# Order of the last four score units in both attention layers of a two-block transformer kernel

## Chip, cores and metric

The kernel runs on the 8 cores of one Trainium2 chip. The batch has 8 rows of 512 tokens with 128 features; each core computes one row, with all weights, and the cores don't talk to each other. The metric is the device time in microseconds of the slowest core, as a median over runs.

## What is computed

x goes through six residual layers: a ReLU MLP, an attention with latent keys and values, the same MLP, a gated MLP whose inputs and weights are rounded to FP4 blocks, an attention with 16 heads of 8 dimensions and a decay table, and the gated MLP again. The reference, cut to the two attentions that the change touches:

```python
# layer 1 of the kernel: latent attention, H = 16 heads of 64, latent width 32
q = einsum('bld,dhk->blhk', x, Wq);  latent = einsum('bld,dc->blc', x, Wkv_down)
k = einsum('blc,chk->blhk', latent, Wk_up);  v = einsum('blc,chk->blhk', latent, Wv_up)
attn = softmax(where(causal, einsum('bqhd,bkhd->bhqk', q, k) / 8, -inf))
out = einsum('bqhd,hdo->bqo', einsum('bhqk,bkhd->bqhd', attn, v), Wout)
# layer 4 of the kernel: 16 heads of 8
att = softmax(where(causal, q @ k.T / sqrt(8), -inf)) * decay_weight_matrix(T)
out = (att @ v) @ W_proj
```

## The kernel before

All six layers lie in one program of hand-written instruction streams, one for each engine, which meet at semaphores (`s.nat`, `s.mx`, `s.ex`, `s.pt`, `s.by_act`, `s.by_dve`, `s.inv`, `s.rx`, `s.bc`, `s.pv`). Nothing is scheduled by a tool: the order of each engine is the order in which its Python function issues.

**Units.** Both attentions use one set of functions (`att_tensor`, `att_scalar`, `att_vector`, with `latent` true for layer 1). The 16 heads are 4 groups of 4; a group has two pairs of heads; a pair has five *units*, so there are 40 units, numbered 0 to 39, and the last group has units 30 to 39. Since the mask is causal, a pair needs 10 blocks of 128 x 128 scores for each of its two heads, and `NAT_PIECES` packs these into five PSUM banks of 512 columns (banks 0 to 4, one for each unit of the pair). Units 3 and 4 of a pair are the last row tile of the one and of the other head, with four blocks each.

**What is done to a unit.** TensorE writes the scores and the mask (`natural`, L458 and L467). VectorE takes negated row maxima (`top`): once for unit 0 (L732), once for units 1 and 2 together (L735, L736), once for units 3 and 4 together (L738, 1024 columns). ScalarE takes exponentials into `probs` (`exps`, L626), each with a sum into `den`; `TOPS` says how many maxima of the pair must be there. TensorE transposes the blocks into bank 5 or 6 in turn (`turn_unit`, L486), five steps behind its scores (`TURN_LAG`). ScalarE (L636) or VectorE (L749 in layer 1, L751 with the decay table as factor in layer 4) copies them to `turned` in SBUF; `turned_by_act` says which. In layer 4, what ScalarE has copied is then multiplied with the decay table by GpSimd (L846). In the text, *turn m* and *copy m* are the transposes and the copy of unit m.

**What is done to a group.** `values(g, a)` (L514) multiplies the turned blocks with the values, for row tiles 0 and 1 (a = 0) and 2 and 3 (a = 1). For the softmax's denominator VectorE takes `1/den` (`inverse`, L757), ScalarE widens it (`widen`, L646), TensorE turns it (`spread`, L524) and ScalarE copies it to `factor` (`copy_spread`, L653); VectorE multiplies (`normalise`, L770). `att_output` (L608) multiplies with the output weights: in layer 1 for groups 0 to 2 ahead (12 matmuls for each half), for group 3 at the end. The residual (L823) and the next layer follow.

**The tail.** The steps run from 0 to 44 (`LAST_STEP` is 45). At step n TensorE issues scores n and turn n - 5. ScalarE issues, at step n, copy n - 3 first (if it is its own) and then exponentials n. VectorE issues copy n - 6, then the maxima. In layer 1 the copies 31, 34, 37 and 39 of the last group are ScalarE's; in layer 4 it has 31 and 33. A turn waits until the copy two units before it has freed its bank. `widen` of the last group stands behind all of ScalarE's copies:

```python
    for n in range(-2, LAST_STEP):
        m = turn_at(n + 2)
        if m is not None and turned_by_act(m, latent):
            copy_turned(m)
        ...
        if 0 <= n < ALL_UNITS:
            exps(n)
    widen(NG - 1)
    copy_spread(NG if latent else 1)
```

Of the kernel before, what the change touches and what calls it, by code (L numbers as in the profile page):

```python
# [12 lines left out]
ALU = mybir.AluOpType  # L13
ACT = mybir.ActivationFunctionType
# [302 lines left out]
LAST_STEP = ALL_UNITS + TURN_LAG  # L317

TOPS = (1, 2, 2, 3, 3)


def turn_at(n):
# [5 lines left out]
def inverse_at(g):  # L328

    if g == NG - 1:  # L330
        return LAST_STEP - 2
    return UNITS * (g + 1) + 3


# [21 lines left out]
def turned_by_act(m, latent):  # L356

    if latent:
        return m % UNITS in (1, 4, 7) or m == ALL_UNITS - 1
    return m % UNITS in (1, 3, 7) and m < ALL_UNITS - 4  # L360


def act_turns(m, latent):
# [33 lines left out]
def turn_source(bank, v, latent):  # L397

    if v == PAIR_UNITS - 1:
        return bank[:, 0:(4 if latent else 2) * P].rearrange("p (h c) -> p h c", h=2)  # L400
    if v < 2 or latent:
        return bank[:, :]
    return bank[:, :].rearrange("p (n c) -> p n c", n=2)
# [24 lines left out]
def att_tensor(pe, k, s, latent, output_weights=None):  # L428
# [40 lines left out]
    def turn_unit(m):  # L469
        pair, v = divmod(m, PAIR_UNITS)  # L470
        g = pair // 2
        out = k.bank[TURNS[m % 2]]
        pe.wait_ge(s.ex, needs_scores(m) + 1)
        if m == 0:

            pe.wait_ge(s.ql if latent else s.v, 2 if latent else 1)
        if latent and m == 1:
            pe.wait_ge(s.v, 1)

        if m >= 2:  # L480
            if turned_by_act(m - 2, latent):
                pe.wait_ge(s.by_act, act_turns(m - 1, latent))
            else:
                pe.wait_ge(s.by_dve, dve_turns(m - 1, latent))
        for n, (h, b) in enumerate(turn_blocks(v, latent)):
            last = pe.transpose(out[:, n * P:(n + 1) * P],  # L486
                                k.probs[:, g % 2, 2 * (pair % 2) + h, b * P:(b + 1) * P], k.ident[:, :])
        last.then_inc(s.pt, 1)
# [70 lines left out]
    for n in range(LAST_STEP):  # L559
        if n < ALL_UNITS:  # L560
            natural(n)
        if latent and n == 1:
            all_values()
        g = project_at(n) if latent else None
        if g is not None:

            pe.wait_ge(s.ql, 1 if g == 2 else 3)
            project(g, VALUES)
        m = turn_at(n)
        if m is not None:  # L570
            turn_unit(m)
        for g in range(NG - 1):
            if latent and n == spread_at(g):
                if g == 0:
                    pe.wait_ge(s.ql, NG)
                spread(g + 1)
            for a in HALVES:
                if n == values_at(g) + a:
                    values(g, a)
        if latent and n in (LAST_STEP - 4, LAST_STEP - 3):  # L580
            att_output(pe, k, s, latent, n - LAST_STEP + 4, range(NG - 1))
        if n == LAST_STEP - 2:
            values(NG - 1, 0)
    spread(NG)
    values(NG - 1, 1)
    for a in HALVES:
        att_output(pe, k, s, latent, a, (NG - 1,) if latent else (0,))
# [27 lines left out]
def att_scalar(act, k, s, latent, before_values=None):  # L615
    def exps(n):
        g, u = divmod(n, UNITS)
        if u == 0 and g >= 2:

            act.wait_ge(s.pt, UNITS * (g - 1))  # L620
            act.wait_ge(s.inv, g - 1)
        act.wait_ge(s.mx, 3 * (n // PAIR_UNITS) + TOPS[u % PAIR_UNITS])
        src = k.bank[u % PAIR_UNITS]
        for h, i, c in NAT_PIECES[u % PAIR_UNITS]:
            head, w, at = 2 * (u // PAIR_UNITS) + h, (i + 1) * P, first_block(i) * P
            last = act.activation(k.probs[:, g % 2, head, at:at + w], src[:, c:c + w], ACT.Exp,  # L626
                                  bias=k.nmax[:, g % 2, i, head:head + 1],
                                  accum_out=k.den[:, g % 2, i, head:head + 1])
        last.then_inc(s.ex, 1)

    def copy_turned(m):
        pair, v = divmod(m, PAIR_UNITS)
        g = pair // 2
        act.wait_ge(s.pt, m + 1)
        wait(act, s.pv, 2 * (g - 1))
        act.activation(turn_places(k.turned[:, g % 2], pair % 2, v, latent),  # L636
                       turn_source(k.bank[TURNS[m % 2]], v, latent), ACT.Copy).then_inc(s.by_act, 1)

    def widen(g):

        w = LD if latent else HD2
        act.wait_ge(s.inv, g + 1)
        if latent:
            wait(act, s.bc, g)
        own = k.rspread[:, :, :, :] if latent else k.rspread[:, :, :, g * HD2:(g + 1) * HD2]
        act.activation(own, k.rden[:, g % 2, :, :].unsqueeze(3).to_broadcast([P, T, G, w]), ACT.Copy)\  # L646
           .then_inc(s.rx, 1)

    def copy_spread(count):
        act.wait_ge(s.bc, count)  # L650
        if latent:
            wait(act, s.yn, count - 1)
        act.activation(k.factor[:, :], k.bank[spread_bank(latent)][:, :], ACT.Copy).then_inc(s.fac, 1)  # L653

    def project(g, bank):
        act.wait_ge(s.q, g + 1)
        wait(act, s.qst[g % 2], 48 * (g // 2))
        if g == 2:
            act.wait_ge(s.qst_second, 48)
        act.activation(k.qpair[:, 2 * (g % 2), :], k.bank[bank][:, :], ACT.Copy).then_inc(s.qh, 1)  # L660

    def project_all(i, done, hi, bank):
        act.wait_ge(done, 1)
        act.activation(k.split[:, i, :], k.bank[bank][:, :], ACT.Copy).then_inc(hi, 1)

    def mask_keys():

        act.wait_ge(s.kin[0], 16 * 3)
        for j in range(ACT_MASKS):
            last = act.activation(k.stack[0:ROWS, j, :], k.kst[0:ROWS, 0, :].bitcast(F32),  # L670
                                  ACT.Copy, scale=k.hmask[0:ROWS, j:j + 1])
        last.then_inc(s.kz, 1)

    def latent_rows():
        act.wait_ge(s.pk, 1)
        act.activation(k.kst[0:ROWS, 0, :], k.bank[LATENT_BANK][0:ROWS, :], ACT.Copy).then_inc(s.kh, 1)

    def all_values():
        bank = k.bank[VALUE_ROWS_BANKS[latent]]
        act.wait_ge(s.vp, 1)  # L680
        if latent:
            act.activation(k.latn[:, :, :].rearrange("p t c -> p (t c)"),
                           bank[:, 0:T * LD], ACT.Copy).then_inc(s.v, 1)
        else:
            values = bank[:, :].rearrange("p (t g h d) -> p g t h d", t=T, g=NG, h=G)
            for g in range(NG):
                last = act.activation(k.v5[:, :, G * g:G * g + G, HD2 * g:HD2 * g + HD2], values[:, g],
                                      ACT.Copy)
            last.then_inc(s.v, 1)

    for a in HALVES:
        turned(act, k, s, a, k.bank[4 + a])
    if latent:
        project(0, PROJECT_BANKS[latent][0])
        latent_rows()
        project(1, PROJECT_BANKS[latent][1])
        before_values()
    else:
        project_all(0, s.pk, s.kh, PROJECT_BANKS[latent][0])
        project_all(2, s.q, s.qh, PROJECT_BANKS[latent][1])  # L700
        all_values()
        act.wait_ge(k.row_masks, 1)
        mask_keys()
    for n in range(-2, LAST_STEP):
        m = turn_at(n + 2)
        if m is not None and turned_by_act(m, latent):
            copy_turned(m)
        g = project_at(n + 2) if latent else None
        if g is not None:
            project(g, VALUES)  # L710
        for g in range(NG - 1):
            if n + 2 == inverse_at(g):
                widen(g)
            if latent and n + 2 == spread_at(g):
                copy_spread(g + 1)
        if 0 <= n < ALL_UNITS:
            exps(n)
        if latent and n == 0:
            all_values()
    widen(NG - 1)  # L720
    copy_spread(NG if latent else 1)


def att_vector(dve, k, s, latent, weights=None):
    def top(n):
# [12 lines left out]
            last = dve.tensor_reduce(own[:, 3, :], k.banks[:, 3:5, :], AX, ALU.max, negate=True)  # L738
        last.then_inc(s.mx, 1)

    def copy_turned(m):
        pair, v = divmod(m, PAIR_UNITS)
        g = pair // 2
        dve.wait_ge(s.pt, m + 1)
        wait(dve, s.pv, 2 * (g - 1))
        out = turn_places(k.turned[:, g % 2], pair % 2, v, latent)
        src = turn_source(k.bank[TURNS[m % 2]], v, latent)
        if latent:
            dve.tensor_copy(out, src).then_inc(s.by_dve, 1)  # L749
        else:  # L750
            dve.tensor_tensor(out, src, decay_places(k, v), ALU.mult).then_inc(s.by_dve, 1)  # L751
# [50 lines left out]
    for n in range(LAST_STEP + 1):  # L802
        m = turn_at(n - 1)
        if m is not None and not turned_by_act(m, latent):
            copy_turned(m)
        if n < ALL_UNITS and n % PAIR_UNITS in (0, 2, 4):
            top(n)
        g = project_at(n - 1) if latent else None
        if g is not None:
# [765 lines left out]
```

## Time and profile before

| | |
|---|---|
| median of 3 runs | 237.29 us (235.46 to 237.51) |
| the profiled execution | 237.14 us |
| its span, slowest core (core 7) | 235.0 us |
| spans of the 8 cores | 231.1 to 235.0 us |
| granted clock, mean over each core's span | 0.943 to 0.978 |
| busy on core 7 | PE 192.1 us, DVE 160.5, ACT 120.7, POOL 65.9 |
| tail of layer 1, last scores to last values | about 82 to 93 us on core 7 |
| tail of layer 4 | about 192 to 200 us on core 7 |

Times in the rows are microseconds from the start of the span of core 7. PE is TensorE's matmuls, PEld its weight loads (which run ahead of the matmuls, so that their starts show when TensorE was let go on), DVE is VectorE, ACT ScalarE, POOL GpSimd. A row's bracket gives the idle time ahead of it and what ended it.

### The profile page before, as it was taken

To read this page: it belongs to the slowest core of one execution; us is meant where nothing else is said; L and a number is where in the kernel's file an instruction comes from. 1 tells how busy PE (TensorE), PEld (TensorE's weight loads), DVE (VectorE), ACT (ScalarE), POOL (GpSimd) and SP (SyncE) were. 2 spreads that over 40 slices of the span, in tenths; PEclk is the share of its full clock that TensorE was granted. 3 is DMA by queue.
4 is the path that set the end of the run, shared out by engine and by line. 5 is a ranking of instruction groups with operands and counts; after the bars stand their busy time and mean duration, and the time that the engine had idled before them with its cause. 6 is when DMAs were issued, how large, how long until landed. Compare 5 with 4: busy or idle time off the path is not lost.

```text
span 235.0 us, 4661 instructions; the slowest of 8 cores (231.1 to 235.0 us)
## 1 busy us (share of the span) xinstructions
PE 192.1 (82%) x1757; PEld 152.9 (65%) x1757; DVE 160.5 (68%) x386; ACT 120.7 (51%) x380; POOL 65.9 (28%) x89
## 2 busy tenths in 40 slices
PE   0796998997897987889776888888888889896964
PEld 0595466675676776678565767766766666874754
DVE  2228678967879652638999532687787955789980
ACT  2243349994979752156211434789696966120211
POOL 3514065000000000323264112794223240132640
PEclk9998699999999999999999799589999999998895
DMA  4664399990000000000000006400000000000001
GB/s 96 169 122 81 68 148 132 133 213 17 3 3 0 4 0 3 0 3 1 0 0 3 0 5 162 103 3 1 3 0 3 1 3 3 0 0 3 0 0 45
DMA packets 8597, 9.01 MB, mean 38 GB/s; under 512 B 1728, under 2 KB 5888, under 8 KB 8576
## 3 DMA queue, kind: packets, MB, share of 16 engines
q1 hardware_dynamic: 7088, 7.41, 17.5%
q10 hardware_dynamic: 1488, 1.31, 2.4%
q8 instruction: 14, 0.23, 0.4%
q14 instruction: 7, 0.06, 0.1%
HBM read 3.74 MB, written 0.26 MB: 17 GB/s over the span
## 4 chain that ended last, share of the span: by engine, by line
PE 44%; DVE 27%; ACT 14%; issue 4%; DMA 4%; POOL 2%; SPq 2%; ACTq 0%; DVEq 0%
PE banks L486 13%; ACT probs L626 9%; PE banks L514 8%; PE banks L458 6%; PE banks L265 3%; DVE arena L1036 3%; DVE arena L1038 3%; DVE nrm L227 3%; PE banks L974 2%; POOL rstd L220 2%; ACT arena L636 2%; DVE arena L1006 2%; PE banks L467 2%; DVE arena L1017 2%; DVE arena L1034 2%
## 5 line engine op out<-in xcount | busy, mean ns | idle before, releaser
L626 ACT ACTIVATE probs<-banks,nmax 128x256 f32<-128x256 f32 (+3 forms) x128 | 65.9, 535 | 6.2 <-DVE nmax L732 3.9
L486 PE MATMUL banks<-ident,probs 128*128 128x128 f32 x304 | 50.0, 286 | 12.4 <-ACT probs L626 10.6
L486 PEld LDWEIGHTS banks<-ident,probs 128*128 128x128 f32 x304 | 34.6, 146 | 18.1 <-ACT probs L626 15.1
L220 POOL TENSOR_TENSOR rstd<-ve,half_neg 128x2 f32<-128x2 f32 x12 | 8.4, 700 | 89.6 <-DVE ve L213 89.6
L189 PEld LDWEIGHTS banks<-ident 128*128 128x128 f32 x250 | 29.4, 193 | 1.2 <-issue 0.4
L189 PE MATMUL banks<-ident 128*128 128x128 f32 x250 | 30.0, 275 | 0.0
L626 ACT ACTIVATION_READ_ACCUMULATOR probs<-banks,nmax 128x1 f32 x128 | 27.5, 215 | 0.0
L636 ACT ACTIVATE arena<-banks 128x512 f32<-128x512 f32 x24 | 14.3, 598 | 19.6 <-PE banks L486 19.2
L735 DVE TENSOR_REDUCE nmax<-banks 128x2 f32<-128x768 f32 x16 | 15.3, 954 | 12.4 <-PE banks L467 12.3
L458 PE MATMUL banks<-stack,qpair 96*128 96x128 f32 (+2 forms) x64 | 21.0, 398 | 2.2 <-ACT probs L626 1.3
L738 DVE TENSOR_REDUCE nmax<-banks 128x2 f32<-128x1024 f32 x16 | 19.4, 1215 | 4.4 <-PE banks L467 4.4
L467 PE MATMUL banks<-mask,ident_b 128*128 128x256 bf16 (+1 forms) x80 | 21.6, 270 | 0.0
L749 DVE COPY arena<-banks 128x512 f32<-128x512 f32 x27 | 18.2, 678 | 4.5 <-PE banks L486 4.3
L249 ACT ACTIVATE nT<-banks 128x256 f32<-128x256 f32 x12 | 4.7, 388 | 31.6 <-PE banks L243 31.5
L458 PE MATMUL banks<-kst,stack 96*128 96x128 f32 (+2 forms) x64 | 20.3, 383 | 0.6 <-DMA stack<-qpair 0.4
L846 POOL TENSOR_TENSOR arena<-arena,decay 128x512 f32<-128x512 f32 x11 | 13.9, 1274 | 23.4 <-ACT arena L636 23.4
L751 DVE TENSOR_TENSOR arena<-banks,decay 128x512 f32<-128x512 f32 (+1 forms) x29 | 17.5, 605 | 1.9 <-PE banks L486 1.6
L732 DVE TENSOR_REDUCE nmax<-banks 128x2 f32<-128x512 f32 x16 | 10.9, 683 | 5.2 <-PE banks L467 5.2
L227 DVE TENSOR_SCALAR nrm<-x,mv,rstd 128x128 f32<-128x128 f32 x24 | 8.5, 456 | 8.7 <-POOL rstd L220 8.6
L458 PEld LDWEIGHTS banks<-stack,qpair 96*128 96x128 f32 x64 | 11.1, 204 | 4.4 <-ACT probs L626 2.1
L467 PEld LDWEIGHTS banks<-mask,ident_b 128*128 128x128 bf16 x80 | 8.0, 100 | 9.1 <-issue 4.9
L951 PE MATMUL banks<-wgu,nT 128*128 128x352 f32 x32 | 12.2, 533 | 1.9 <-ACT nT L249 1.9
(133 smaller groups left out, 326.4 us busy)
## 6 DMA issues: line engine op xcount, KB each, us to landing
stack<-qpair SPq DMA_DIRECT2D x9, 256.0 KB, 7.0
stack<-qpair SPq DMA_DIRECT2D x6, 128.0 KB, 3.4
decay<-in_decay SPq DMA_DIRECT2D x1, 640.0 KB
kst<-split SPq DMA_DIRECT2D x3, 192.0 KB, 3.3
qpair<-split SPq DMA_DIRECT2D x3, 192.0 KB, 3.9
w<-in_L_ffn_W SPq DMA_DIRECT2D x2, 256.0 KB, 5.4
probs<-in_L_attn_Wq ACTq DMA_DIRECT2D x1, 512.0 KB, 5.2
probs<-in_L_attn_Wout ACTq DMA_DIRECT2D x2, 256.0 KB, 6.1
```

Of the source, the lines that this page charges most:

```text
L189: pe.matmul(k.bank[bank][:, 0:P], k.ident[:, :], k.ident[:, :], start=True, stop=True)
L227: last = dve.tensor_scalar(k.nrm[:, t, :], k.x[:, t, :], k.mv[:, t, 0:1], k.rstd[:, t:t + 1], ALU.subtract, ALU.mult)
L458: pe.matmul(out[:, c:c + w], queries(g, j, i), keys(g, j, w), start=(h, i, c) == pieces[0], stop=False)
L467: pe.matmul(diagonal, k.ident_b[:, :], mask, start=False, stop=True).then_inc(s.nat, 1)
L486: last = pe.transpose(out[:, n * P:(n + 1) * P], k.probs[:, g % 2, 2 * (pair % 2) + h, b * P:(b + 1) * P], k.ident[:, :])
L514: last = pe.matmul(out[h * 32:(h + 1) * 32, i * P:(i + 1) * P], val, k.turned[:, g % 2, h, c:c + P], start=first, stop=final)
L626: last = act.activation(k.probs[:, g % 2, head, at:at + w], src[:, c:c + w], ACT.Exp, bias=k.nmax[:, g % 2, i, head:head + 1], accum_out=k ...
L636: act.activation(turn_places(k.turned[:, g % 2], pair % 2, v, latent), turn_source(k.bank[TURNS[m % 2]], v, latent), ACT.Copy).then_inc(s. ...
L735: dve.tensor_reduce(own[:, 2, :], k.banks[:, 1:3, P:4 * P], AX, ALU.max, negate=True)
L738: last = dve.tensor_reduce(own[:, 3, :], k.banks[:, 3:5, :], AX, ALU.max, negate=True)
L749: dve.tensor_copy(out, src).then_inc(s.by_dve, 1)
L751: dve.tensor_tensor(out, src, decay_places(k, v), ALU.mult).then_inc(s.by_dve, 1)
```

## The change

It touches the last four units (`TAIL` is 36) of both attention layers, and nothing ahead of them.

- ScalarE: for n from 36 to 39, exponentials n are issued ahead of copy n - 3. So exponentials 37 now stand ahead of copy 34 in layer 1, and exponentials 36 ahead of copy 33 in layer 4.
- VectorE: the joint maximum of units 38 and 39 becomes two, one for each head, one at step 38 and one at step 39 (`last_top`). Exponentials 38 wait for the first, exponentials 39 for the second (`LAST_TOPS`).
- The last `inverse` is due one step earlier (`LAST_STEP - 3`). In layer 1 `widen` is issued ahead of copies 37 and 39.
- Turn 39 goes to bank 4, which held the scores of unit 39, instead of bank 6, and no longer waits for copy 37.
- TensorE in layer 1: turns 37, 38 and 39 follow each other, then `spread`, then the second half of the output for groups 0 to 2, then both halves of the values.
- Layer 4: copy 37 goes from VectorE to ScalarE, and its decay to GpSimd.

```diff
 TOPS = (1, 2, 2, 3, 3)
+LAST_TOPS = (1, 2, 2, 3, 4)
+TAIL = ALL_UNITS - 4
+def turn_bank(m):
+    return 4 if m == ALL_UNITS - 1 else TURNS[m % 2]
...
     if g == NG - 1:
-        return LAST_STEP - 2
+        return LAST_STEP - 3
...
-    return m % UNITS in (1, 3, 7) and m < ALL_UNITS - 4
+    return m % UNITS in (1, 3, 7)
...
-        if m >= 2:
+        if 2 <= m < ALL_UNITS - 1:
             if turned_by_act(m - 2, latent):
...
-        if latent and n in (LAST_STEP - 4, LAST_STEP - 3):
-            att_output(pe, k, s, latent, n - LAST_STEP + 4, range(NG - 1))
-        if n == LAST_STEP - 2:
+        if latent and n == LAST_STEP - 4:
+            att_output(pe, k, s, latent, 0, range(NG - 1))
+        if not latent and n == LAST_STEP - 2:
             values(NG - 1, 0)
-    spread(NG)
+    if latent:
+        spread(NG)
+        att_output(pe, k, s, latent, 1, range(NG - 1))
+        values(NG - 1, 0)
+    else:
+        spread(NG)
     values(NG - 1, 1)
...
     for n in range(-2, LAST_STEP):
+        if TAIL <= n < ALL_UNITS:
+            exps(n)
+        if latent and n == ALL_UNITS:
+            widen(NG - 1)
         m = turn_at(n + 2)
         if m is not None and turned_by_act(m, latent):
             copy_turned(m)
...
-        if 0 <= n < ALL_UNITS:
+        if 0 <= n < TAIL:
             exps(n)
...
-    widen(NG - 1)
+    if not latent:
+        widen(NG - 1)
...
+    def last_top(n):
+        h = n - (ALL_UNITS - 2)
+        dve.wait_ge(s.nat, n + 1)
+        last = dve.tensor_reduce(k.nmax[:, (NG - 1) % 2, T - 1, G - 2 + h:G - 1 + h], k.bank[3 + h], AX, ALU.max,
+                                 negate=True)
+        last.then_inc(s.mx, 1)
...
-        if n < ALL_UNITS and n % PAIR_UNITS in (0, 2, 4):
+        if n in (ALL_UNITS - 2, ALL_UNITS - 1):
+            last_top(n)
+        elif n < ALL_UNITS and n % PAIR_UNITS in (0, 2, 4):
             top(n)
```

TensorE, layer 1, from turn 37 to the last values, before. The rows with `ident,probs` are turns, `wvo,yT` is the output of groups 0 to 2, `arena,latn` the values, `ident,rspread` the spread.

```order
L486 MATMUL banks<-ident,probs 128x128 [waits l1_by_dve,l1_ex]
L486 MATMUL banks<-ident,probs 128x128 x3
L608 MATMUL banks<-wvo,yT 128x128 [waits l1_ex,l1_yn]
L608 MATMUL banks<-wvo,yT 128x128 x5
L486 MATMUL banks<-ident,probs 128x128 [waits l1_by_dve,l1_ex]
L486 MATMUL banks<-ident,probs 128x128 x3
L514 MATMUL banks<-arena,latn 32x128 [waits l1_by_act,l1_by_dve]
L514 MATMUL banks<-arena,latn 32x128 x11
L486 MATMUL banks<-ident,probs 128x128 [waits l1_by_act,l1_ex]
L486 MATMUL banks<-ident,probs 128x128 x3
L524 MATMUL banks<-ident,rspread 128x128 [waits l1_yn,l1_rx]
L514 MATMUL banks<-arena,latn 32x128 [waits l1_by_act,l1_by_dve]
```

The same stretch in the changed kernel, whose lines have other numbers.

```order
L494 MATMUL banks<-ident,probs 128x128 [waits l1_by_dve,l1_ex]
L494 MATMUL banks<-ident,probs 128x128 x3
L494 MATMUL banks<-ident,probs 128x128 [waits l1_by_dve,l1_ex]
L494 MATMUL banks<-ident,probs 128x128 x3
L494 MATMUL banks<-ident,probs 128x128 [waits l1_ex]
L494 MATMUL banks<-ident,probs 128x128 x3
L532 MATMUL banks<-ident,rspread 128x128 [waits l1_yn,l1_rx]
L532 MATMUL banks<-ident,rspread 128x128 x3
L621 MATMUL banks<-wvo,yT 128x128 [waits l1_ex,l1_yn]
L621 MATMUL banks<-wvo,yT 128x128 x5
L522 MATMUL banks<-arena,latn 32x128 [waits l1_by_act,l1_by_dve]
L522 MATMUL banks<-arena,latn 32x128 x11
```

The three turns have moved together, the spread is ahead of six output matmuls of each row tile and of both values, and the last turn waits for exponentials alone.

ScalarE, layer 4, the end of the exponentials, before. `probs,den` rows are exponentials (128x128 and 128x384 are one unit), `arena` is a copy of turned blocks, `rspread` is `widen`, `factor` the spread's copy.

```order
L636 ACTIVATE arena<-banks 128x2x256 [waits l4_pv,l4_pt]
L626 ACTIVATE probs,den<-banks,nmax 128x128 [waits l4_mx]
L626 ACTIVATE probs,den<-banks,nmax 128x384
L626 ACTIVATE probs,den<-banks,nmax 128x128 [waits l4_mx]
L626 ACTIVATE probs,den<-banks,nmax 128x384
L626 ACTIVATE probs,den<-banks,nmax 128x512 [waits l4_mx] x2
L646 ACTIVATE rspread<-rden 128x16x8 [waits l4_inv]
L653 ACTIVATE factor<-banks 128x512 [waits l4_bc]
```

The same stretch in the changed kernel.

```order
L640 ACTIVATE probs,den<-banks,nmax 128x128 [waits l4_mx]
L640 ACTIVATE probs,den<-banks,nmax 128x384
L650 ACTIVATE arena<-banks 128x2x256 [waits l4_pv,l4_pt]
L640 ACTIVATE probs,den<-banks,nmax 128x128 [waits l4_mx]
L640 ACTIVATE probs,den<-banks,nmax 128x384
L640 ACTIVATE probs,den<-banks,nmax 128x512 [waits l4_mx] x2
L650 ACTIVATE arena<-banks 128x2x256 [waits l4_pv,l4_pt]
L660 ACTIVATE rspread<-rden 128x16x8 [waits l4_inv]
L667 ACTIVATE factor<-banks 128x512 [waits l4_bc]
```

Copy 33 has moved behind the exponentials of unit 36, and copy 37 has come in behind the last exponentials.

## Rows read from the trace of the kernel before

**Rows 1.** Cores: span and mean granted clock of two cores.
```profile
core 1: 231.1 us, clock 0.978
core 7: 235.0 us, clock 0.944
```

**Rows 2.** Timeline, tail of layer 1: start, duration, engine, line, operation, idle before.
```profile
81.08 0.69 DVE L770 TENSOR_TENSOR yT<-banks,factor 128x512 f32<-128x512 f32 x1 [0.32 <-PE banks L514]
81.21 0.23 PE L467 MATMUL banks<-mask,ident_b 128*128 128x128 bf16 x1
...
81.92 0.69 DVE L749 COPY arena<-banks 128x512 f32<-128x512 f32 x1 [0.16 <-PE banks L486]
...
82.53 1.22 DVE L738 TENSOR_REDUCE nmax<-banks 128x2 f32<-128x1024 f32 x1
82.68 0.60 ACT L636 ACTIVATE arena<-banks 128x512 f32<-128x512 f32 x1 [1.46 <-PE banks L486]
...
84.24 0.42 PEld L486 LDWEIGHTS banks<-ident,probs 128*128 128x128 f32 x4 [1.09 <-ACT probs L626]
...
84.63 1.42 PEld L608 LDWEIGHTS banks<-wvo,yT 128*128 128x128 f32 x12
...
85.56 0.25 DVE L757 RECIPROCAL rden<-den 128x16 f32<-128x16 f32 x1
85.97 0.47 PEld L486 LDWEIGHTS banks<-ident,probs 128*128 128x128 f32 x4
...
89.17 0.42 PEld L486 LDWEIGHTS banks<-ident,probs 128*128 128x128 f32 x4 [0.20 <-issue]
...
89.87 0.60 ACT L636 ACTIVATE arena<-banks 128x512 f32<-128x512 f32 x1 [2.56 <-PE banks L486]
90.36 0.62 ACT L646 ACTIVATE rspread<-rden 128x512 f32<-128x512 f32 x1
91.03 0.42 PEld L524 LDWEIGHTS banks<-ident,rspread 128*128 128x128 f32 x4 [1.44 <-ACT rspread L646]
...
91.62 1.47 PEld L514 LDWEIGHTS banks<-arena,latn 128*32 128x32 f32 x56 [0.17 <-issue]
```

**Rows 3.** Timeline, tail of layer 4.
```profile
190.15 0.41 DVE L736 TENSOR_REDUCE nmax<-banks 128x2 f32<-128x256 f32 x1
...
192.10 0.60 ACT L636 ACTIVATE arena<-banks 128x512 f32<-128x512 f32 x1 [2.05 <-PE banks L486]
...
192.60 0.36 ACT L626 ACTIVATE probs<-banks,nmax 128x128 f32<-128x128 f32 x1
192.78 1.27 POOL L846 TENSOR_TENSOR arena<-arena,decay 128x512 f32<-128x512 f32 x1 [2.96 <-ACT arena L636]
...
193.66 0.42 PEld L486 LDWEIGHTS banks<-ident,probs 128*128 128x128 f32 x4 [1.30 <-ACT probs L626]
...
195.27 1.36 DVE L751 TENSOR_TENSOR arena<-banks,decay 128x512 f32<-128x512 f32 x2 [0.22 <-PE banks L486]
...
196.08 0.42 PEld L486 LDWEIGHTS banks<-ident,probs 128*128 128x128 f32 x4 [0.41 <-ACT probs L626]
...
197.93 0.42 DVE L751 TENSOR_TENSOR arena<-banks,decay 128x256 f32<-128x256 f32 x1 [0.47 <-PE banks L486]
...
198.41 1.25 PEld L514 LDWEIGHTS banks<-arena,v 128*32 128x32 f32 x48 [0.32 <-DVE arena L751]
```

**Rows 4.** Chain that ended last, tail of layer 4: start, length, what.
```profile
192.70 1.83 ACT probs L626 x8
```

**Rows 5.** The page's costliest groups: a maximum over 256 columns for each of two heads.
```profile
L732 DVE TENSOR_REDUCE nmax<-banks 128x2 f32<-128x512 f32 x16 | 10.9, 683 | 5.2 <-PE banks L467 5.2
```

**Rows 6.** Windows of layer 1's tail: length, PE busy (matmuls), granted clock, DMA share, GB/s.
```profile
88.00:92.00 4.00, 2.80 (x53) 1.00 0.00 0
```

**Rows 7.** Chain that ended last, core 4 and then core 7: the kernel's last matmuls.
```profile
229.01 1.62 PE banks L974 x12
...
229.38 2.94 PE banks L974 x12
```

More of the change, by code:

```diff
@@ L471, in turn_unit @@
         g = pair // 2
-        out = k.bank[TURNS[m % 2]]
+        out = k.bank[turn_bank(m)]
         pe.wait_ge(s.ex, needs_scores(m) + 1)
@@ L621, in exps @@
             act.wait_ge(s.inv, g - 1)
-        act.wait_ge(s.mx, 3 * (n // PAIR_UNITS) + TOPS[u % PAIR_UNITS])
+        tops = TOPS if n < ALL_UNITS - PAIR_UNITS else LAST_TOPS
+        act.wait_ge(s.mx, 3 * (n // PAIR_UNITS) + tops[u % PAIR_UNITS])
         src = k.bank[u % PAIR_UNITS]
@@ L636, in copy_turned @@
         act.activation(turn_places(k.turned[:, g % 2], pair % 2, v, latent),
-                       turn_source(k.bank[TURNS[m % 2]], v, latent), ACT.Copy).then_inc(s.by_act, 1)
+                       turn_source(k.bank[turn_bank(m)], v, latent), ACT.Copy).then_inc(s.by_act, 1)
     def widen(g):
@@ L746, in copy_turned @@
         out = turn_places(k.turned[:, g % 2], pair % 2, v, latent)
-        src = turn_source(k.bank[TURNS[m % 2]], v, latent)
+        src = turn_source(k.bank[turn_bank(m)], v, latent)
         if latent:
```

## The prediction

> **What bounds the kernel now.** I read the list of cores first, then the chain that ended last, then the timeline of the two tails on the slowest core. The cores differ by clock and little else: the one with the lowest time has the highest mean clock [rows 1]. The chain goes through both tails without leaving them, mostly on TensorE. So what is taken off a tail comes off the kernel, since everything behind it on the chain starts from it.
>
> Two waits are to be seen. In layer 1, TensorE has issued turn 39 at 89.17 + 0.42 = 89.59 and then sits idle for 1.44 until the spread at 91.03 [rows 2]. The reciprocal was ready at 85.81. The inverse is there; ScalarE stands at copy 39 (89.87, for which it had idled 2.56) and widens only behind it, at 90.36. In layer 4 the chain runs through ScalarE: it idles 2.05 before copy 33 at 192.10 and then has the exponentials of units 36 to 39 in a row, the first two units of which are 1.83 on the chain [rows 3, 4]. TensorE idles 1.30 for the first. Yet the maxima of unit 36 were there at 190.15 + 0.41 = 190.56 [rows 3]: it was the copy in front that held them.
>
> **Part 1, layer 1: exponentials 37 ahead of copy 34.** ScalarE idled 1.46 ahead of copy 34, so from 81.22; the maxima of units 36 and 37 are one count, so exponentials 37 can fill that time (0.92, half of the 1.83 of [rows 4]) and end by 82.2, under the same idle. Copy 34 stays at 82.68 to 83.28, since it waits for its turn. Turn 36 waited for exponentials 37 and came at 84.24 [rows 2]. It now waits for copy 34 (83.28), and stands behind turn 35.
>
> **Part 2, layer 1: maxima by head.** The joint maximum costs 1.22 [rows 2]; one over 512 columns costs 0.68 [rows 5], so the two cost 0.15 more. That is small beside where the first one stands: ahead of `normalise` and copy 33. Scores 38 are complete at 81.21 + 0.23 = 81.44, so it runs from 81.48 to 82.16; `normalise` (0.69) then ends near 82.8 and copy 33 near 83.4, where it ended at 82.61 [rows 2]. What is queued behind it is turn 35, which needs copy 33 (bank 6), and behind that turn 36. Turn 35 starts at about 83.45, turn 36 one turn (0.42) later, at 83.9: gain 0.35 against 84.24, not the 0.9 that copy 34 alone would allow. Bounds: 0.0 if the three VectorE steps don't overlap at their edges, 0.9 if they don't matter. I take 0.35. Later in the queue nothing is late: maximum 39 ends at 84.0, exponentials 38 and 39 at about 84.1 and 84.9, copies 35 and 36 at 84.8 and 85.4, `inverse` at 85.6.
>
> **Part 3, layer 1: the order of TensorE and the early `widen`.** From turn 36 on TensorE's work is the same: turns, 24 output matmuls, spread, values. From 84.24 to 91.62 it lasts 7.38, of which 1.44 is the idle time and 0.20 an issue gap ahead of turn 39, which now follows a turn without one [rows 2]. In the new order turn 37 is at 85.6 (84.24 to 85.97 before is 1.73), turns 38 and 39 at 86.1 and 86.5, the spread at 86.95. `widen` runs from 85.65 to 86.3, so the spread is not held. Copies 37 and 39 by ScalarE end at 86.9 and 87.7, copy 38 by VectorE at 87.3, all under the output matmuls that now stand behind the spread (87.4 to 88.7). The last values start at 91.62 - 1.44 - 0.20 - 0.35 = 89.63. **Gain 2.0**, bounds 1.4 (a part of the idle time comes back as a wait for `rx`, or turn 36 gains nothing) and 2.5.
>
> **Part 4, layer 4: exponentials 36 ahead of copy 33.** Exponentials 36 run from 190.6 to 191.6, in ScalarE's idle time. Copy 33 stays at 192.10, and exponentials 37, 38, 39 take the places of 36, 37, 38: each 0.92 earlier. Their maxima must keep up: before, the joint one was enough. Scores 38 and 39 are complete about when they were, VectorE is free, and the one-head maxima end at about 192.4 and 193.1, ahead of 193.5 and 194.2 when they are wanted. Turn 35 then waits for copy 33 (192.70) and no longer for exponentials; turn 36 comes at about 193.66, where turn 35 came [rows 3]; copy 36 ends at 195.0 (before 195.27 + 0.68 = 195.95), turn 38 comes at 195.15 (before 196.08), values 0, turn 39 and copy 39 follow, and the last values start at 197.48 (before 198.41). **Gain 0.93**, bounds 0.4 and 1.2 (then TensorE itself is the limit).
>
> **Part 5, layer 4: copy 37 to ScalarE, decay to GpSimd.** It takes 0.68 from VectorE [rows 3], which is not late in the tail now. Turn 37 comes at 194.35; ScalarE is at exponentials 39 until 194.9, copies from 195.05 to 195.65, and GpSimd multiplies for 1.27 [rows 3], from 195.73 to 197.0. The last values want it at 197.48: 0.45 to spare, cost nothing. The decay took 1.27 against 0.68 for the same product on VectorE [rows 3]. The Trainium skill's GPSIMD Engine Reference (Performance versus the Vector engine) says that elementwise work on two tensors takes about twice as long there, and to keep it on the Vector engine; the rows agree on the factor. By that rule this part would be a loss, and it is a rival below.
>
> **Bank 4 and the rest.** Turn 39 waited for copy 37; its bank is now free when exponentials 39 end, which turn 38 has waited for anyway: nothing. `normalise` and the output of group 3 follow the last values as before.
>
> **Sum.** 2.0 + 0.93 = 2.9 off the profiled execution of 237.14 us (span 235.0 and 2.1 around it): 234.2. The median shown is 237.29, 0.15 above that execution: 237.3 - 2.9 = 234.4. The mechanism's bounds are 1.8 and 3.7, so 233.6 to 235.5. The clock adds to them: the same twelve last matmuls took 1.62 on core 4 and 2.94 on core 7 [rows 7], 1.32 apart and near a factor of two, as the lower (1.2 GHz) and upper (2.4 GHz) level would have it. One such draw more or less moves the slowest core by 1.3.
>
> **Rivals.** A: VectorE's queue. The first one-head maximum holds copy 33 longer, or holds `inverse`, and layer 1 gains only 1.0: 237.3 - 1.0 - 0.93 = 235.4. For it: in part 2 the three steps leave TensorE no slack. Against: `inverse` has 1.3 to spare before the spread.
>
> B: GpSimd is last in layer 4. With the row's durations the way of block 37 is 0.60 + 1.27 instead of 0.68, 1.19 longer. If that stood on the path, the gain of 0.93 would become a loss of 0.26: 237.3 - 2.0 + 0.26 = 235.6. Decided by whether the decay ends after 197.5. Against: GpSimd has been idle since 194.05.
>
> C: the change doesn't do what it says in layer 1: the spread also waits for `yn` of group 2, or the last values for copies 37 to 39, and the 1.44 of idle time come back there: 237.3 - (2.0 - 1.44) - 0.93 = 235.8. Against: that `normalise` ends at 82.8, and the copies up to 2 us ahead.
>
> D, the other side: the clock falls in the tail of layer 1. There it was granted 1.00 while TensorE was busy 2.80 of 4 us [rows 6]. TensorE's 5.7 us of work from turn 36 to the last values would take 2.94/1.62 = 1.81 times as long at the lower level: 4.7 more, 239.1, slower by 0.8%. It decides from 3.6 us of such work on. For it: other order, other pauses (turns 35 and 36 later behind turn 34). Against: the idle time that could let the clock fall is what goes. The Trainium skill's page TensorE: Matmul & The Clock Gate (What's actually happening) says that the clock is granted by recent activity in windows that run free of the kernel. By it the draws of [rows 7] are dealt anew after any shift of the program; the rows of two cores that do the same work show such a draw.
>
> **How the numbers follow.** Forecast 0.62, A 0.13, B 0.08, C 0.08, D 0.05, other draws of the clock 0.04. The predicted time is the forecast's, 234.4. The range takes the forecast's 233.6 to 235.5 with one draw of the clock, 1.3, mostly above, since a lower draw must favour all eight cores, and reaches A, B and C: 233.0 to 236.2. A measurement of this kernel can tell a change of about 1%, 2.4 us, from none; 2.9 lies only 0.5 beyond it. Faster takes nearly all of the forecast: 0.61. Same takes A, B, C and the rest: 0.34. Slower by over 1% needs D and a lost draw: 0.05.
>
> **What would show it.** Layer 1: no idle time ahead of the spread; turn 36 about 0.35 earlier, held by turn 35 and that by copy 33; the start of the last values 5.75 us behind that of turn 36 (before 7.38). Layer 4: from copy 33 to the start of the last values 5.4 us (before 6.31), with copy 39 as the releaser and not GpSimd. Wrong, if the spread still waits for `widen`, if GpSimd releases the last values, or if both tails are shorter by this much and the total is not.

## The result, and the profile after

The changed kernel takes 235.31 us (median of 4 runs, 233.9 to 235.75) against 237.38 for the kernel before: 2.07 us less, ratio 0.9917 with a 95% interval of 0.9887 to 0.9946. 234.4 was forecast. The time is inside the range and the gain is clear of noise, but it is 0.8% and not the 1.2% of the forecast, and so under the 1% that the prediction set for "faster". Some executions of a kernel lie per cents above the rest, so the ratios here and below leave out every run more than 1.5% above the fastest of its kernel, or with one die's cores at a lower clock and over 1% longer, while medians and means leave out none unless a number of runs is said.

The list of cores of the profiled execution (235.48 us), four of its eight rows:

```profile
core 0: 227.9 us, clock 0.958
...
core 2: 229.0 us, clock 0.955
...
core 4: 233.4 us, clock 0.944
...
core 7: 231.2 us, clock 0.970
```

One core, 4, lies more than 2 us over all others; seven lie at 231.2 or less. The mean of the eight spans is 230.0 us, and 232.8 in the profiled execution of the kernel before: 2.8 less. So nearly the whole forecast is in the mean, and not in the slowest core.

For the tails I use two marks that every kernel has: the weight load of scores 38 and that of the last output matmuls. Before, on core 7 (timeline):

```profile
80.86 0.19 PEld L458 LDWEIGHTS banks<-kst,stack 96*128 96x128 f32 x1 [0.20 <-issue]
...
93.97 0.52 PEld L608 LDWEIGHTS banks<-wvo,yT 128*128 128x128 f32 x4 [0.17 <-DVE yT L770]
...
191.05 0.19 PEld L458 LDWEIGHTS banks<-stack,qpair 96*128 96x128 f32 x1 [0.20 <-issue]
...
200.54 0.97 PEld L608 LDWEIGHTS banks<-wp,yT 128*128 128x128 f32 x8 [0.88 <-DVE yT L770]
```

These are 13.11 us in layer 1 and 9.49 in layer 4. After, on core 4, the tail of layer 1, which answers to [rows 2]:

```profile
82.88 0.19 PEld L466 LDWEIGHTS banks<-kst,stack 96*128 96x128 f32 x1 [0.20 <-issue]
...
83.49 0.69 DVE L764 TENSOR_REDUCE nmax<-banks 128x1 f32<-128x512 f32 x1 [0.72 <-PE banks L475]
...
84.10 0.68 DVE L797 TENSOR_TENSOR yT<-banks,factor 128x512 f32<-128x512 f32 x1
84.69 0.60 ACT L650 ACTIVATE arena<-banks 128x512 f32<-128x512 f32 x1 [0.55 <-PE banks L494]
84.70 0.68 DVE L776 COPY arena<-banks 128x512 f32<-128x512 f32 x1
...
85.52 1.07 PE L494 MATMUL banks<-ident,probs 128*128 128x128 f32 x8 [0.87 <-DVE arena L776]
...
87.40 0.24 DVE L784 RECIPROCAL rden<-den 128x16 f32<-128x16 f32 x1
87.66 1.34 PEld L494 LDWEIGHTS banks<-ident,probs 128*128 128x128 f32 x12
87.67 0.63 ACT L660 ACTIVATE rspread<-rden 128x512 f32<-128x512 f32 x1 [0.89 <-DVE rden L784]
...
88.97 0.47 PEld L532 LDWEIGHTS banks<-ident,rspread 128*128 128x128 f32 x4
...
93.95 0.52 PEld L621 LDWEIGHTS banks<-wvo,yT 128*128 128x128 f32 x4 [0.17 <-DVE yT L797]
```

The spread (88.97) has no idle time ahead of it; `widen` was done 0.67 earlier. The three turns are one row of twelve. Turns 35 and 36 are one row of eight, and what ended TensorE's idle 0.87 ahead of them is VectorE's copy 33 at 84.70, behind `normalise` and the first one-head maximum, in that order. The tail is 93.95 - 82.88 = 11.07: 2.04 shorter. Layer 4, which answers to [rows 3]:

```profile
190.33 0.19 PEld L466 LDWEIGHTS banks<-stack,qpair 96*128 96x128 f32 x1 [0.20 <-issue]
...
191.38 0.60 ACT L650 ACTIVATE arena<-banks 128x512 f32<-128x512 f32 x1 [0.49 <-PE banks L494]
...
192.94 0.42 PEld L494 LDWEIGHTS banks<-ident,probs 128*128 128x128 f32 x4 [0.43 <-ACT probs L640]
...
194.98 1.28 POOL L875 TENSOR_TENSOR arena<-arena,decay 128x512 f32<-128x512 f32 x1 [1.65 <-ACT arena L650]
...
196.78 1.25 PEld L522 LDWEIGHTS banks<-arena,v 128*32 128x32 f32 x48 [0.32 <-DVE arena L778]
...
198.91 0.97 PEld L621 LDWEIGHTS banks<-wp,yT 128*128 128x128 f32 x8 [0.88 <-DVE yT L797]
```

The tail is 8.58, 0.91 shorter. VectorE's copy 39 releases the last values (196.78); GpSimd's decay ended at 196.26. The lengths of both tails are the same on all eight cores within 0.02 us.

From copy 33 to the last values it is 196.78 - 191.38 = 5.40, as forecast. In layer 1 the values are one row, so that the start of the last ones can't be read; from turn 36 (85.49 + 0.43 = 85.92) to the last output it takes 93.95 - 85.92 = 8.03, and 93.97 - 84.24 = 9.73 before: 1.70 less, where the forecast's 7.38 to 5.75 is 1.63.

So the two terms were there in full, 2.04 + 0.91 = 2.95, and the slowest core had only some 2.0 of it. That is what the experiments are about, and which part of the change brings which term.

### The profile page after: what moved, and what is told of

It is laid out like the page before. It is cut to its first block, busy times and chain, and to the rows that moved or that the text cites. A ratio compares the mean times of both kernels' runs of the same rounds, so it can differ in the third digit from the quotient of the medians.

```text
span 233.4 us, 4662 instructions; the slowest of 8 cores (227.9 to 233.4 us)
## 1 busy us (share of the span) xinstructions
PE 192.9 (83%) x1757; PEld 154.6 (66%) x1757; DVE 159.8 (68%) x387; ACT 121.2 (52%) x381; POOL 67.2 (29%) x90
## 2 busy tenths in 40 slices
DMA packets 8597, 9.01 MB, mean 39 GB/s; under 512 B 1728, under 2 KB 5888, under 8 KB 8576
## 4 chain that ended last, share of the span: by engine, by line
PE 44%; DVE 28%; ACT 14%; issue 5%; DMA 4%; POOL 2%; SPq 2%; ACTq 0%; DVEq 0%
PE banks L494 13%; ACT probs L640 8%; PE banks L522 8%; PE banks L466 6%; PE banks L265 3%; DVE arena L1065 3%; DVE arena L1067 3%; DVE nrm L227 3%; POOL rstd L220 2%; DVE arena L1035 2%; PE banks L1003 2%; PE banks L475 2%; DVE arena L1046 2%; ACT arena L650 2%; DVE arena L1063 2%
## 5 line engine op out<-in xcount | busy, mean ns | idle before, releaser
L494 PE MATMUL banks<-ident,probs 128*128 128x128 f32 x304 | 49.4, 286 | 11.5 <-ACT probs L640 7.8
L189 PEld LDWEIGHTS banks<-ident 128*128 128x128 f32 x250 | 30.3, 198 | 1.1 <-issue 0.2
L189 PE MATMUL banks<-ident 128*128 128x128 f32 x250 | 31.0, 281 | 0.0
L650 ACT ACTIVATE arena<-banks 128x512 f32<-128x512 f32 x25 | 15.0, 598 | 14.3 <-PE banks L494 13.7
L466 PE MATMUL banks<-stack,qpair 96*128 96x128 f32 (+2 forms) x64 | 20.5, 390 | 2.3 <-ACT probs L640 1.3
L875 POOL TENSOR_TENSOR arena<-arena,decay 128x512 f32<-128x512 f32 x12 | 15.2, 1281 | 24.1 <-ACT arena L650 24.1
L466 PE MATMUL banks<-kst,stack 96*128 96x128 f32 (+2 forms) x64 | 21.0, 397 | 0.3
L757 DVE TENSOR_REDUCE nmax<-banks 128x2 f32<-128x1024 f32 x14 | 17.0, 1213 | 2.5 <-PE banks L475 2.5
L778 DVE TENSOR_TENSOR arena<-banks,decay 128x512 f32<-128x512 f32 (+1 forms) x28 | 16.8, 601 | 2.0 <-PE banks L494 1.8
```

What stands on the lines that cost most here:

```text
L189: pe.matmul(k.bank[bank][:, 0:P], k.ident[:, :], k.ident[:, :], start=True, stop=True)
L466: pe.matmul(out[:, c:c + w], queries(g, j, i), keys(g, j, w), start=(h, i, c) == pieces[0], stop=False)
L494: last = pe.transpose(out[:, n * P:(n + 1) * P], k.probs[:, g % 2, 2 * (pair % 2) + h, b * P:(b + 1) * P], k.ident[:, :])
```

## The experiments

Tails in us on every core (within 0.02), by the marks above:

| kernel | layer 1 | layer 4 |
|---|---|---|
| before (also e8) | 13.11 | 9.50 |
| changed (also e3) | 11.07 | 8.59 |
| e1, layer 1 only | 11.07 | 9.50 |
| e2, layer 4 only | 13.11 | 8.59 |
| e4, e10, two moves more | 10.55 | 8.20 |
| e5, joint maximum | 10.55 | 9.01 |
| e6, copy 37 on VectorE | 11.07 | 8.59 |
| e7, unit 39 in bank 6 | 11.61 | 8.59 |
| e11, copies first | 11.40 | 9.50 |
| e12, late widen | 12.50 | 8.59 |

**e1 and e2: one layer each.** The whole change, but only in one of the two attentions; every edit asks first which layer it is in:

```diff
+def changed(latent):
+    return latent          # e1; "return not latent" in e2
...
-        if TAIL <= n < ALL_UNITS:
+        if changed(latent) and TAIL <= n < ALL_UNITS:
             exps(n)
```

> Layer 1 as changed, layer 4 as before. The tail of layer 1 is measured from the weight load of scores 38 to that of the last output matmuls: 13.11 us before, 11.07 with the whole change; that of layer 4: 9.49 before, 8.58 with the change. Theory 1 (each tail is shorter by its own amount, and the missing 0.9 us of the total lies in which core draws the slow clock): tail of layer 1 11.07, tail of layer 4 9.49, the mean over the cores' spans 2.0 below that of before, the time 1.2 to 2.4 below. Theory 2 (a shorter tail of layer 1 lets the clock or a queue behind it lose something): tail as in theory 1, but the stretch from there to the scores of layer 4's tail is longer by 0.5 or more in the mean over the cores, and the mean span is only 1.0 to 1.5 below.

> Layer 4 as changed, layer 1 as before. Theory 1: tail of layer 1 13.11, tail of layer 4 8.58, the mean over the cores' spans 0.9 below that of before, the time 0.4 to 1.4 below. Theory 2, for this layer: the stretch behind the tail (layer 5) is longer than before by 0.4 or more in the mean over the cores, and the mean span is within 0.4 of before.

**e3: the changed kernel once more**, in the same series.

> The changed kernel itself, beside the two halves. Theory 1: mean over the cores' spans 2.8 to 3.0 below before, and the sum of what the halves give within 0.3; the time of the slowest core 2.0 to 3.0 below. Theory 2: mean over the cores less than 2.3 below, and less than the halves' sum by 0.5 or more.

Each ran 12 times on one chip, beside 29 runs of the kernel before. From the spans of all cores of all these runs:

| kernel | median time | mean of the cores' spans | slowest core over that mean |
|---|---|---|---|
| before | 236.55 | 232.66 | 1.74 |
| e1 | 235.79 (ratio 0.9957, 0.9932 to 0.9981) | 230.98 | 2.86 |
| e2 | 235.62 (0.9961, 0.9944 to 0.9979) | 231.76 | 1.81 |
| e3 | 234.53 (0.9873, 0.9845 to 0.9902) | 229.85 | 2.45 |

The ratio of e3 rests on seven of its 12 runs, the others on all. The means fall by 1.68, 0.90 and 2.81; such a fall has a standard error of about 0.2. The two halves add up to 2.58, the whole gives 2.81, the tails say 2.04, 0.91 and 2.95. So theory 1 holds for the mean in e2 and e3. In e1 the fall is 0.36 short of the tail, nearly two standard errors, and it lies between what the two theories wanted (2.0 and 1.0 to 1.5); theory 2's other sign, a longer stretch behind the tail, isn't there in the one trace of e1 (95.8 us in the mean of its cores, where two traces of the kernel before have 95.8 and 95.3). Theory 1 also wanted e1's time 1.2 to 2.4 lower, and it is 0.76 lower. Between the mean and the slowest core of a run, 0.7 is lost in e3, 1.1 in e1, and 0.1 in e2.

How sure is the 0.7 of e3? The difference of the mean times, 2.10, has a standard error of 0.42, so 2.9 isn't ruled out by it. The seven runs that the ratio keeps are 1.27% faster, about 3.0 us, and in them the slowest core lies 1.81 over the mean, 0.1 more than before. The five others make the 0.7. In each of these the slowest core is one of the nine, of 96, with a mean granted clock of 0.943 or 0.944. These nine took 233.4 us and all others 229.5; in the runs of the kernel before, the 32 such cores of 232 took 233.5 and the others 232.5. So the cores with that clock stood where they stood before the change, and the others 3.0 lower. What gives a core that clock is not shown.

Where cores differ can be seen in one run of e6, whose cores 0 and 1 stood 0.06 us apart (127.13 and 127.19 on their chains) just ahead of layer 3's last matmuls. The chain on core 0:

```profile
129.39 1.60 PE banks L1003 x12
131.00 2.68 PE banks L189 x24
...
134.94 1.11 PE banks L541 x2
...
145.77 0.66 PE banks L494 x4
```

and on core 1:

```profile
129.81 2.93 PE banks L1003 x12
132.74 3.72 PE banks L189 x24
...
137.52 1.11 PE banks L541 x2
...
148.32 1.03 PE banks L494 x4
```

Their windows there (the last three columns are the granted clock, DMA share, GB/s), core 0 first:

```profile
129.00:136.00 7.00, 6.03 (x44) 5.08 (x44) 2.88 (x15) 3.04 (x8) 1.39 (x2) 1.00 0.00 0
```

```profile
129.00:136.00 7.00, 6.95 (x38) 6.52 (x37) 2.93 (x15) 2.58 (x6) 1.39 (x2) 0.59 0.00 0
```

The same work at 1.00 and at 0.59 of the clock: 2.6 us apart at the projection (L541). From the end of layer 1's tail to the scores of layer 4's, the eight cores of e6 took 93.8 to 97.4 us. The Trainium skill's page TensorE: Matmul & The Clock Gate (What's actually happening) has the clock follow recent activity in windows that don't start with the kernel. Two cores with one program and two clocks fit that, and don't show it by themselves.

**e8: the kernel before once more.** It asks whether the stretch ahead of the change had become slower too.

> The kernel before, for a second trace of it. Tails 13.1 and 9.5 on every core. The stretch ahead of layer 1's tail took 78.4 to 81.0 us by core in its first trace and up to 82.9 in traces of the changed kernels, whose instructions are the same there. If that is a draw and no effect of the change, it reaches 82 or more here on some core; if the change slows it, it stays within 78 to 81.

It reached scores 38 of layer 1 at 78.9 to 82.8 us, by core, and the changed kernel at 78.6 to 82.9 in its first trace. By the test set for it this is a draw, and no effect of the change.

**e9: padded.** A try at the cause of the 0.7, on another chip than e1 to e4.

```diff
     values(NG - 1, 1)
+    if latent:
+        warm(pe, k, 5, 19)
     for a in HALVES:
```

> The changed kernel with 19 more matmuls of the identity into a free bank in layer 1, between the last values and the last output: about 2.0 us of TensorE work that puts layer 1's tail back to its old length (13.1) without its old order. So far the slowest core lies 1.7 and 1.8 us over the mean of the cores where that tail is long (before, e2) and 2.5 to 2.9 where it is short (e1, e3, e4). Theory (the shift of all that follows deals the slow clock of the middle stretch anew, and cores that were late before the tail can now be late again behind it): slowest core over mean 1.6 to 2.0, mean over the cores 231.8, as e2. Rival (it is the new order of the tail, or chance): 2.3 or more.

The size was wrong. The 19 matmuls are 38 rows, two for each, on core 1 in the timeline:

```profile
91.14 4.32 PEld L189 LDWEIGHTS banks<-ident 128*128 128x128 f32 x38 [0.20 <-issue]
95.38 0.97 PEld L623 LDWEIGHTS banks<-wvo,yT 128*128 128x128 f32 x8
```

So the tail did not go back to 13.1; from scores 38 to this output it took 14.62, where the changed kernel takes 10.39 (82.88 to 93.27): 4.2 more. It can't decide between theory and rival: in the three runs that its ratio keeps the slowest core lies 1.89 over the mean, as theory wanted, but with a mean of 235.9 instead of 231.8, and the kernel before lies 2.4 over its mean in the same series.

It was slower than before (240.12 in those three runs; ratio 1.0131, 1.0085 to 1.0178), and by more than was put in. The mean of the cores is 3.5 over the 232.4 of the kernel before in its series (the 8 of 11 runs that its ratio keeps). Up to the first output the tail of layer 1 is 14.62 - 12.43 = 2.19 longer than before (93.29 - 80.86 = 12.43 on core 7), and that of layer 4 is 0.91 shorter, which makes 1.3; some 2.2 came on top. In its profile cores 1, 2 and 7 took 101.1 to 101.5 us from that output to the scores of layer 4's tail, core 4 took 96.5, and the cores of the changed kernel 95.7 to 97.9. Windows of core 1 and core 4 in that stretch (granted clock third from the end):

```profile
152.00:166.00 14.00, 12.69 (x69) 9.86 (x68) 10.96 (x18) 10.63 (x39) 12.26 (x18) 0.71 0.15 34
```

```profile
152.00:166.00 14.00, 12.44 (x120) 9.69 (x124) 11.84 (x19) 13.58 (x49) 12.68 (x18) 1.00 0.04 10
```

So core 1 lost time at a lower clock, 0.71 against 1.00. That the padding is why it drew that clock is not shown.

**e5: the joint maximum back.**

```diff
-        tops = TOPS if n < ALL_UNITS - PAIR_UNITS else LAST_TOPS
+        tops = TOPS
...
-        if n in (ALL_UNITS - 2, ALL_UNITS - 1):
-            last_top(n)
-        elif n < ALL_UNITS and n % PAIR_UNITS in (0, 2, 4):
+        if n < ALL_UNITS and n % PAIR_UNITS in (0, 2, 4):
             top(n)
```

> The changed kernel with the joint maximum of units 38 and 39 back, in both layers (all else as changed). Theory (VectorE's queue holds layer 1: the first one-head maximum stands ahead of normalise and copy 33): copy 33 ends 0.6 us earlier, turn 36 waits for copy 34 only and the tail of layer 1 is shorter, 10.5 us instead of 11.07, although the exponentials of units 38 and 39 come 0.5 later. In layer 4 copies 34 and 36 come 0.34 later, and the tail is 8.9 instead of 8.59. Rival (the maxima by head are what brings the gain of layer 1): tail of layer 1 11.3 or more.

Layer 1's tail is 10.55, shorter by 0.52 than with maxima by head; layer 4's is 9.01, longer by 0.42. Its timeline in layer 1 (core 0):

```profile
83.15 0.69 DVE L776 COPY arena<-banks 128x512 f32<-128x512 f32 x1 [0.16 <-PE banks L494]
...
83.75 1.22 DVE L757 TENSOR_REDUCE nmax<-banks 128x2 f32<-128x1024 f32 x1
83.90 0.60 ACT L650 ACTIVATE arena<-banks 128x512 f32<-128x512 f32 x1 [0.56 <-PE banks L494]
83.95 0.42 PEld L494 LDWEIGHTS banks<-ident,probs 128*128 128x128 f32 x4 [0.33 <-issue]
84.61 0.42 PEld L494 LDWEIGHTS banks<-ident,probs 128*128 128x128 f32 x4 [0.24 <-issue]
```

Copy 33 is ahead of the maximum. Turn 35 follows it at 83.95, and turn 36 at 84.61 follows ScalarE's copy 34, which ends at 84.50. That is rival A's mechanism, in a size between. The maxima by head cost layer 1 half a microsecond and save layer 4 nearly as much.

**e6: copy 37 of layer 4 on VectorE.**

```diff
-    return m % UNITS in (1, 3, 7)
+    return m % UNITS in (1, 3, 7) and m < ALL_UNITS - 4
```

> The changed kernel with copy 37 of layer 4 back on VectorE, with its decay, and nothing on GpSimd for it. Theory (GpSimd had 0.5 us to spare and VectorE idle time in front of copy 38): tail of layer 4 8.6, as with the change; layer 1 11.07. Rival B (GpSimd ends last): tail of layer 4 8.3 or less. A third possibility, that VectorE is now short of time: 8.9 or more.

8.59, as with GpSimd. This part of the change does nothing to the tail.

**e7: unit 39 in bank 6.**

```diff
-    return 4 if m == ALL_UNITS - 1 else TURNS[m % 2]
+    return TURNS[m % 2]
...
-        if 2 <= m < ALL_UNITS - 1:
+        if m >= 2:
```

> The changed kernel with turn 39 in bank 6 again, so that it waits for copy 37. The prediction gave the other bank no value. By the trace of the changed kernel copy 37 of layer 1 ends 0.5 us after turn 39 starts, since widen now stands ahead of it: tail of layer 1 11.6; in layer 4 copy 37 is done 0.9 ahead of turn 39: tail 8.6. If the prediction holds: 11.07 and 8.59.

Layer 1's tail is 11.61; turn 39 (87.28, core 0) waits for ScalarE's copy 37:

```profile
87.31 0.63 PE L494 MATMUL banks<-ident,probs 128*128 128x128 f32 x4 [0.34 <-ACT arena L650]
```

So bank 4 is worth 0.54 in layer 1 and nothing in layer 4.

**e11: copies ahead of exponentials.**

```diff
-        if TAIL <= n < ALL_UNITS:
-            exps(n)
...
-        if 0 <= n < TAIL:
+        if 0 <= n < ALL_UNITS:
             exps(n)
```

> The changed kernel with ScalarE's old order: copy n - 3 ahead of exponentials n also for the last four units. By the prediction this order is worth nothing or little in layer 1 by itself (turn 36 is held by copy 33; now exponentials 37 end 0.3 after that): tail 11.4; and all of the gain in layer 4: tail 9.5 instead of 8.59. Rival (the maxima by head bring layer 4's gain): tail of layer 4 9.0 or less.

11.40 and 9.50, as expected. In layer 1 turn 36 comes 82.15 - 78.77 = 3.38 behind scores 38, as in the kernel before, and waits for exponentials again (core 0):

```profile
82.15 0.42 PEld L494 LDWEIGHTS banks<-ident,probs 128*128 128x128 f32 x4 [0.34 <-ACT probs L640]
```

Without ScalarE's new order all of layer 4's gain (0.91) is gone, and 0.33 of layer 1's. The gains don't simply add: with that order but the joint maximum (e5) layer 4 keeps 0.49 of its 0.91, so it needs both.

**e12: `widen` behind the copies.**

```diff
-        if latent and n == ALL_UNITS:
-            widen(NG - 1)
...
-    if not latent:
-        widen(NG - 1)
+    widen(NG - 1)
```

> The changed kernel with widen of layer 1 behind copies 37 and 39 again, TensorE's new order kept. Theory: widen starts behind copy 39, 2.1 us later, and TensorE idles 1.45 ahead of the spread as before, now with the output matmuls behind it: tail of layer 1 12.5. Rival (TensorE's order alone would do): 11.1.

12.50, with the old idle time ahead of the spread (core 0):

```profile
90.02 0.62 ACT L660 ACTIVATE rspread<-rden 128x512 f32<-128x512 f32 x1
90.69 0.42 PEld L532 LDWEIGHTS banks<-ident,rspread 128*128 128x128 f32 x4 [1.44 <-ACT rspread L660]
```

The early `widen` is worth 1.43. All else in layer 1 together is worth 13.11 - 12.50 = 0.61, of which 0.34 is the earlier turn 36.

**e4 and e10: two moves more**, to beat both kernels.

```diff
+        if latent and n == ALL_UNITS - 2:
+            pass
+        elif latent and n == ALL_UNITS - 1:
+            last_top(n - 1)
+            last_top(n)
-        if n in (ALL_UNITS - 2, ALL_UNITS - 1):
+        elif n in (ALL_UNITS - 2, ALL_UNITS - 1):
             last_top(n)
...
-        if not latent and n == LAST_STEP - 2:
-            values(NG - 1, 0)
...
     else:
         spread(NG)
+        values(NG - 1, 0)
```

> The changed kernel with two moves more. In layer 1 VectorE takes the maximum of unit 38 behind copy 33, just ahead of that of unit 39; in layer 4 TensorE turns unit 39 and does the spread ahead of the first half of the values. If copy 33 holds turns 35 and 36, as the prediction has it, copy 33 ends 0.6 earlier, turn 36 waits for copy 34 instead and comes 0.5 earlier: tail of layer 1 10.6. In layer 4 the last values no longer wait for copy 39 (0.32 idle) and one issue gap goes, unless GpSimd's decay of unit 37 is then last: tail of layer 4 8.3. Mean over the cores 0.6 to 0.8 below the changed kernel, time 0.3 to 1.2 below it. Rival: the exponentials of unit 38, whose maximum now comes 1.2 later, hold ScalarE, turn 37 and the inverse, and the tail of layer 1 is 11.1 or longer.

> The kernel of e4 again, since its first series was short (5 runs). Tails 10.55 and 8.2, mean over the cores 0.9 below the changed kernel, so 3.8 below before; time of the slowest core 233.5 to 234.

Tails 10.55 and 8.20 in both. Times 233.53 us against 236.55 (5 runs; ratio 0.9866, 0.9842 to 0.9889) and 233.52 against 237.38 (6 runs; 0.9848, 0.9806 to 0.9889). The mean of the cores in the first is 228.7, 1.1 below e3, and in the second 228.6 over the five runs that its ratio keeps, 3.8 below before, as expected. By the slowest core no gain over the changed kernel is shown: 0.9866 and 0.9873 are the ratios of e4 and e3. In layer 4 the values are one row, which no copy holds, and GpSimd's decay (193.66 + 1.28 = 194.94, core 7) is done just before the second half of them, which by a third of the row's length starts at 195.05:

```profile
193.66 1.28 POOL L879 TENSOR_TENSOR arena<-arena,decay 128x512 f32<-128x512 f32 x1 [1.64 <-ACT arena L649]
...
194.41 1.92 PEld L522 LDWEIGHTS banks<-arena,v 128*32 128x32 f32 x72 [0.17 <-issue]
```

## Why the prediction was right, and where it missed

- **Part 1** (exponentials 37 early, turn 36 no longer behind them): right. e11 takes it away, and turn 36 waits for exponentials 37 again; 0.33 us.
- **Part 2** (the maxima by head hold copy 33, and turn 36 gains 0.35 of a possible 0.9): right in place and size. After scores 38, turn 36 came at 84.24 - 80.86 = 3.38 before, and at 3.04 after (85.49 + 0.43 - 82.88). e5 shows the rest: the joint maximum gives 0.52 more.
- **Part 3** (order of TensorE and early `widen`): forecast 2.0 with part 2, measured 2.04. e12 puts 1.43 of it on `widen`, where the idle time was 1.44 [rows 2]; from turn 36 on it gained 1.70.
- **Part 4** (exponentials 36 ahead of copy 33): forecast 0.93, measured 0.91, and e11 shows that none of it comes without this. That the maxima keep up because they are by head was only half seen: with the joint one the tail is 0.42 longer.
- **Part 5** (GpSimd has 0.45 to spare): right. The decay ended 0.52 ahead of the last values, and e6 makes no difference. Rival B falls, and with it the loss that the rule quoted beside part 5 would give: the factor of two in the duration is there, but it is not on the path.
- **Bank 4, "nothing"**: wrong. It looked at what turn 39 waited for in the old order, where copy 37 was long done. In the new order `widen` stands ahead of copy 37 and turn 39 comes earlier, and the bank saves 0.54 (e7). The sum did not miss by it, since part 3 was worked out without that wait.
- **The sum** is the step that missed. It rests on "what is taken off a tail comes off the kernel", and took what every core gains, 2.9, as what the slowest gains. Every core gained 2.95 in the tails, the mean of the cores 2.8, the median time 2.07 and 2.02 in two series. So the prediction's own sign of being wrong, both tails shorter by this much and the total not, came in part. The clock was put down as a spread on both sides, mostly above, and that spread covers it. Whether the middle should have been lower, and the chance of more than 1% (0.61) smaller, these series can't say: one has a ratio of 0.9917, the other of 0.9873.
- **"The cores differ by clock and little else"** was read from two cores. The mean clock doesn't order them: in the same trace core 6 has the lowest clock and all but the shortest span.

```profile
core 6: 231.3 us, clock 0.943
```

- **Rivals**: A's mechanism is real and was within part 2 already. C is out: the spread waits for nothing. D did not occur: the granted clock in the changed tail was 1.00 (third from the end, core 4), and 1.00 inside both tails on every core of the traces before and after.

```profile
82.00:94.00 12.00, 11.13 (x181) 9.93 (x173) 6.24 (x12) 6.29 (x17) 0.00 (x0) 1.00 0.01 2
```

What stays open is whether the 0.7 is more than a draw, and its cause. In the long series the slowest core lies 1.74 and 1.81 over the mean where layer 1's tail is long (before, e2), and 2.86, 2.45 and 2.48 where it is short (e1, e3, e4), which fits that a shift deals the clock of the middle stretch anew. But the 2.45 falls to 1.81 in the seven runs that e3's ratio keeps. In the later series, on another chip, the kernel before lay 2.41 over its mean and e10 2.42, so nothing was lost there. Single runs don't follow the length of the tail either (e12, long, 2.8; e7 and e5, short, 1.3 and 1.6). And e9, which was to decide, was mis-sized. The explanation is argued and not shown.

## What to carry to other kernels

When an engine idles ahead of a wait, look at what its partner does first in its own queue: both large terms here were one instruction of ScalarE that stood behind another which was not ready. Splitting a reduction to have its first half sooner pays only where nothing urgent is queued behind it; the same edit cost 0.52 us in one layer and saved 0.42 in the other. And where the metric is the slowest of eight cores with clocks of their own, work out what every core gains, and allow for the metric giving back some of it: here 0 to 1.1 us, by series.

## What the runs showed of the hardware

- Tails of 8 to 13 us, at a granted clock of 1.00, repeat within 0.02 us over the cores and over the traces of one kernel. The cores differ ahead of them and between them: in the changed kernel's trace they reached scores 38 of layer 1 at 78.6 to 82.9 us, and took 95.0 to 97.2 us from the end of that tail to the scores of layer 4's.
- Twelve matmuls of L1003 took 1.60 us at a granted clock near 1.00 and 2.93 where it fell to the lower level, 1.2 GHz instead of 2.4; four transposes took 0.66 and 1.03 (e6, cores 0 and 1).
- GpSimd took 1.27 us for the product with the decay table that VectorE did in 0.68, and where it ended 0.5 us ahead of its consumer the tail was the same with either (8.59, e6).
- After 4.3 us of matmuls that only keep TensorE busy (e9), the mean of the cores was 3.5 us over the kernel before, where the tails account for 1.3. Core 1 ran part of the stretch behind them at a granted clock of 0.71. Three runs and one trace; why is not shown.
